# One fp32 row of mask bias, an earlier third projection, one scaling on ScalarE, and the waits of the front placed anew

**Profile.** One profiled execution on the slowest core, in us unless ns is written; L12 is line 12 of the kernel. 1 busy time (PEld: TensorE's weight loads), 2 busy tenths in 40 slices (PEclk: granted clock), 3 DMA queues, 4 the chain that ended last, 5 costly groups with the idle time before them and its releaser, 6 DMA issues.

```text
span 137.5 us, 2615 instructions; the slowest of 8 cores (133.6 to 137.5 us)
## 1 busy us (share of the span) xinstructions
PE 115.3 (84%) x811; PEld 87.6 (64%) x811; DVE 93.5 (68%) x356; ACT 72.2 (52%) x220; POOL 68.6 (50%) x75
## 2 busy tenths in 40 slices
PE   5958539988896388669599999999999998987992
PEld 2438224857375167548388877788877866666991
DVE  6597604684565982999988997777987797642421
ACT  3222670580112614065297766886667865856450
POOL 2270625098240730769698985959855790000200
PEclk9999965896599959999999999999999999999999
DMA  4599980000000000000000000000000000000011
GB/s 96 152 272 310 270 295 23 5 0 0 0 0 0 2 0 0 0 5 0 0 5 0 5 0 0 0 5 2 2 5 0 0 0 0 5 0 2 0 38 38
DMA packets 3609, 5.28 MB, mean 38 GB/s; under 512 B 1013, under 2 KB 2556, under 8 KB 3596
## 3 DMA queue, kind: packets, MB, share of 16 engines
q1 hardware_dynamic: 2956, 4.99, 12.4%
q10 hardware_dynamic: 608, 0.07, 0.4%
q0 software_dynamic: 32, 0.07, 0.2%
HBM read 4.86 MB, written 0.26 MB: 37 GB/s over the span
## 4 chain that ended last, share of the span: by engine, by line
PE 60%; DMA 10%; POOL 8%; DVE 8%; issue 6%; ACT 4%; ACTq 1%; SPq 1%; DVEq 0%; POOLq 0%
PE bank L1105 9%; PE bank L1073 7%; PE bank L1085 6%; DMA bias<-bias_part 6%; PE bank L1130 6%; PE bank L942 5%; POOL w_lo L625 4%; DMA x<-in_x_dram 4%; PE bank L1041 3%; PE bank L1034 3%; PE bank L1021 3%; PE bank L854 2%; PE bank L855 2%; PE bank L856 2%; PE bank L1090 2%
## 5 line engine op out<-in xcount | busy, mean ns | idle before, releaser
L654 POOL TENSOR_TENSOR rope_b<-rope_s,rope_tab 128x512 f32<-128x512 f32 x16 | 20.4, 1277 | 20.7 <-DVE rope_s L484 20.4
L663 POOL TENSOR_TENSOR qk<-rope_a,rope_b 128x512 f32<-128x512 f32 x15 | 19.2, 1281 | 2.4 <-DVE rope_a L487 1.3
L1073 PE MATMUL bank<-qk 64*128 64x128 f32 (+1 forms) x128 | 15.4, 361 | 4.4 <-DVE rope_a L487 2.6
L793 ACT ACTIVATE turned<-bank 128x512 f32<-128x512 f32 x32 | 17.4, 597 | 2.8 <-PE bank L1090 2.6
L610 POOL TENSOR_TENSOR rstd<-var_eps,minus_half 128x2 f32<-128x2 f32 x8 | 5.7, 710 | 23.6 <-DVE var_eps L330 23.6
L1105 PE MATMUL bank<-turned,val 128*64 128x256 f32 (+1 forms) x128 | 13.9, 337 | 3.4 <-DVE oT L532 1.7
L800 ACT ACTIVATE probs<-bank,nmax 128x128 f32<-128x128 f32 x32 | 11.8, 370 | 7.2 <-DVE nmax L505 7.2
L802 ACT ACTIVATE probs<-bank,nmax 128x256 f32<-128x256 f32 x32 | 15.4, 483 | 0.0
L1105 PEld LDWEIGHTS bank<-turned,val 128*64 128x64 f32 x128 | 8.2, 136 | 10.6 <-issue 8.5
L505 DVE CUSTOM_DVE_ANT_0 bank<-bank,causal 128x256 f32<-128x256 f32 x32 | 14.9, 465 | 0.0
L1085 PE MATMUL bank<-ident,probs 128*128 128x128 f32 x96 | 13.1, 273 | 0.0
(11 more groups left out here) (130 smaller groups left out, 278.4 us busy)
## 6 DMA issues: line engine op xcount, KB each, us to landing
w_attn<-in_w_attn_dram SPq DMA_DIRECT2D x3, 512.0 KB, 9.3
wmod<-in_wmod_dram SPq DMA_DIRECT2D x4, 192.0 KB, 4.6
w<-in_w_dram SPq DMA_DIRECT2D x2, 256.0 KB, 7.6
rope_tab<-in_rope_dram SPq DMA_DIRECT2D x1, 512.0 KB, 8.3
woT<-in_woT_dram SPq DMA_DIRECT2D x1, 512.0 KB, 10.5
x<-in_x_dram SPq DMA_DIRECT2D x2, 128.0 KB, 3.8
out_dram<-x SPq DMA_DIRECT2D x2, 128.0 KB, 1.7
m<-in_m_dram SPq DMA_DIRECT2D x1, 128.0 KB, 5.0
```

Of the source, the lines that this page charges most:

```text
L654: pool.tensor_tensor(rope_b[:, u % 2, :], rope_s[:, u % 2, :], rope_tab[:, 2:4, :].rearrange("p a t -> p (a t)"), ALU.mult)\
L663: pool.tensor_tensor(qk[:, u % QK_DEPTH, :], rope_a[:, u % 2, :], rope_b[:, u % 2, :], ALU.add)\
L793: act.activation(turned[:, h % 4, :], turn_bank(u, side)[:, :], ACT.Copy).then_inc(turned_out, 1)
L1073: last = pe.matmul(score_bank(h)[:, at], pair[:, queries], pair[:, keys], start=True, stop=True)
```

**Timings so far.**

- time, median of 2: 138.73 us (138.68 to 138.78)
- the profiled execution: 139.34 us, span of its slowest core 137.5 us
- busy of that span: TensorE 115.3 us, VectorE 93.5, ScalarE 72.2, GpSimd 68.6

**Computes.**

```python
h = _layernorm(x) * (1 + ca) + sa
x = x + ga * scan(h)                                  # SCAN
h = _layernorm(x) * (1 + cb) + sb                     # CHOOSE
mask_logits = einsum('bl,lxy->bxy', h @ m1, m2) + mb  # mb: 8 x 64, the mask bias
quant_mask = argmax(mask_logits, axis=-1)
relu = relu(einsum('ai,aji->aj', h, w1p[j, quant_mask]))
x = x + gb * (einsum('ai,aij->aj', relu, w2p[j, quant_mask]) + b2)
h = _layernorm(x) * (1 + ca1) + sa1                   # ATTEND
q, k, v = h @ wq.T, h @ wk.T, h @ wv.T                # 16 heads of 64, q and k rotated
x = x + ga1 * (softmax(causal(q k^T / 8)) v) @ wo.T
x = x + gb1 * low_rank_gelu(h)                        # GELU
```

**Patch.** The bias arrives as one fp32 row of 640 in row 0 of a zeroed tile, and the bias products use the fp32 ones matrix. The first weight is rounded ahead of ScalarE's load of the Exp table. GpSimd splits the third weight only after row 1's xn of the choice layer. On TensorE, row 1's first bias product moves into row 0's output product, which is cut in two halves; the third projection goes ahead of row 0's first value product, the second value product ahead of row 1's output product, the fourth projection ahead of the second scores. VectorE's order between the first rotation and the loop follows. Row 1's third scaling (of ATTEND) becomes rstd * x + shift on ScalarE, with shift = -mean * rstd made on GpSimd. The bias and output products of row 1 use another bank.

```diff
+FIRST_V_BANKS = (6, 3)
+FEED_Y = (1, 7)
...
+        bias = sb("bias", [P, BIAS_ROWS])
...
-            sp.dma_start(full(bias_rows), a["bias_rows"]).then_inc(s_bias, 16)
+            sp.wait_ge(cleared, 1)
+            sp.dma_start(bias[0:1, :], a["bias"]).then_inc(s_bias, 16)
...
-            dve.wait_ge(s_bias, 16)
-            for i in range(3):
-                dve.tensor_copy(bias_part[:, i, :], bias_rows[:, :]).then_inc(bias_split, 1)
-                if i < 2:
-                    dve.wait_ge(bias_split, 2 * i + 1)
-                    dve.tensor_tensor(bias_rows[:, :], bias_rows[:, :], bias_part[:, i, :], ALU.subtract)\
-                       .then_inc(bias_split, 1)
-                    dve.wait_ge(bias_split, 2 * i + 2)
...
             rotate_swap(1)
+            rotate_cos(1)
             add_turned(0)
-            rotate_cos(1)
+            rotate_swap(2)
             for half in range(2):
                 pick_hidden(1, half)
             row_max(0)
             row_max(1)
-            find_gate(ATTEND)
-            rotate_swap(2)
             rotate_cos(2)
-            apply_gate(CHOOSE, 1, bank[3][:, 0:T])
+            invert(0)
+            apply_gate(CHOOSE, 1, bank[FEED_Y[1]][:, 0:T])
             add_step(dve, CHOOSE, 1)
-            invert(0)
             row_max(2)
-            row_max(3)
             rotate_swap(3)
             rotate_cos(3)
+            row_max(3)
             next_stats(CHOOSE, 1)
+            dve.tensor_scalar(minus_mean[:, :], mean_var[:, ATTEND, NT:2 * NT, 0], -1.0, None, ALU.mult)\
+               .then_inc(negated, 1)
+            find_gate(ATTEND)
...
-                if u == 0:
-                    normalise(ATTEND, 1)
...
-            for i in range(3):
-                split_w_attn(i)
+            split_w_attn(0)
+            split_w_attn(1)
             find_rstd(CHOOSE, 1)
+            pool.wait_ge(each["xn"][1], nth("xn", CHOOSE))
+            split_w_attn(2)
             find_rstd(ATTEND, 0)
...
                 if u == 4:
                     find_rstd(ATTEND, 1)
+                    pool.wait_ge(negated, 1)
+                    pool.wait_ge(each["rstd"][1], nth("rstd", ATTEND))
+                    pool.tensor_tensor(shift[:, :], minus_mean[:, :], rstd[:, ATTEND, NT:2 * NT], ALU.mult)\
+                        .then_inc(shifted, 1)
+                if u == 1:
+                    pool.wait_ge(added_by_dve, 1)
                 times_sine(u)
...
-            act.wait_ge(bias_split, 5)
-            for i in range(3):
-                act.dma_start(bias3[i:i + 1, :].rearrange("o (c n) -> o c n", n=P), bias_part[:, i, :])\
-                   .then_inc(s_bias3, 16)
...
+            round_weights(0)
             act.activation(unused[:, :], ident[:, 0:1], ACT.Exp)
-            round_weights(0)
...
             for u in range(UNITS):
+                if u == 1:
+                    act.wait_ge(each["rstd"][1], nth("rstd", ATTEND))
+                    act.wait_ge(shifted, 1)
+                    for j in range(NT):
+                        last = act.activation(xn[:, 1, j, :], x[:, NT + j, :], ACT.Identity, bias=shift[:, j:j + 1],
+                                              scale=rstd[:, ATTEND, NT + j:NT + j + 1])
+                    last.then_inc(each["xn"][1], 1)
...
-                pe.matmul(bank[1 + 2 * r + j][:, :], ones3[:, :], bias3[:, 0:F], start=True, stop=False)
+                pe.matmul(bank[1 + 2 * r + j][:, :], ones[:, :], bias[:, 0:F], start=True, stop=False)
...
-            pe.wait_ge(s_bias3, 48)
+            pe.wait_ge(s_bias, 16)
...
-            feed_out(0)
+            pe.wait_ge(L[CHOOSE]["picked"][0], 2)
+            feed_bias(0)
+            pe.wait_ge(each["gated"][1], nth("gated", SCAN))
+            mask_bias(1, 0)
+            feed_out(0, 0)
             pe.wait_ge(uv_copied, 1)
             to_d_major(CHOOSE, 1, halves(bank[4]))
-            mask_bias(1, 0)
+            feed_out(0, 1)
             find_logits(1, 0)
...
             turn_hits(1, 1, 1)
+            project(2)
...
             first_v(0)
             find_first(1, (3, 4))
             scores(0)
-            feed_out(1)
+            pe.wait_ge(L[CHOOSE]["picked"][1], 2)
             first_v(1)
-            project(2)
-            pe.wait_ge(each["gated"][1], nth("gated", CHOOSE))
+            pe.wait_ge(L[CHOOSE]["hid"][1], 2)
+            feed_bias(1)
+            for half in range(2):
+                feed_out(1, half)
+            project(3)
+            pe.wait_ge(L[ATTEND]["v"][0], 2)
             scores(1)
-            project(3)
```

More of the change, by code:

```diff
@@ L32 @@
 FAR = 3e38
-FIRST_V_BANKS = (6, 7)
+FIRST_V_BANKS = (6, 3)
+FEED_Y = (1, 7)
 HIDDEN_BANKS = ((6, 7), (5, 7))
@@ L78, in program @@
         rope_tab = sb("rope_tab", [P, 4, T])
-        ones3 = sb("ones3", [P, P], BF16)
         filler = sb("filler", [P, 512], BF16)
@@ L96, in program @@
         ones = sb("ones", [P, P])
-        bias_rows = sb("bias_rows", [BIAS_ROWS // P, P])
-        bias_part = sb("bias_part", [BIAS_ROWS // P, 3, P], BF16)
-        bias3 = sb("bias3", [P, BIAS_ROWS], BF16)
+        bias = sb("bias", [P, BIAS_ROWS])
         m1T = sb("m1T", [P, D])
@@ L127, in program @@
         rstd = sb("rstd", [P, 4, TILES])
+        minus_mean = sb("minus_mean", [P, NT])
+        shift = sb("shift", [P, NT])
         xn = sb("xn", [P, ROWS, NT, D])
@@ L168, in program @@
         s_bias = sem("bias_rows_loaded")
-        s_bias3 = sem("bias_parts_spread")
         s_scan_w = sem("scan_output_weight_loaded")
@@ L192, in program @@
         bg_turned = sem("minus_bg")
-        bias_split = sem("bias_split_step")
         narrow = sem("bf16_constants")
@@ L226, in program @@
         oT_ps, oT_out, y_add = (sem(f"attend_{n}") for n in ("oT_ps", "oT", "y_add"))
+        negated = sem("attend_row1_minus_mean")
+        shifted = sem("attend_row1_shift")
         s_ps, nmax_done, exp_done, inverted, inv_done, turned_ps, turned_out = (
@@ L416, in _ @@
             dve.memset(ones[:, :], 0.0)
-            dve.memset(ones3[:, :], 0.0)
             dve.memset(bout[:, :], 0.0)
-            dve.memset(bias3[:, :], 0.0)
+            dve.memset(bias[:, :], 0.0)
             dve.memset(m1T[DH:, :], 0.0)
@@ L423, in _ @@
             dve.wait_ge(cleared, 1)
-            dve.memset(ones[0:1, :], 1.0)
-            dve.memset(ones3[0:3, :], 1.0).then_inc(consts_set, 1)
+            dve.memset(ones[0:1, :], 1.0).then_inc(consts_set, 1)
             dve.wait_ge(s_x[0], 16)
@@ L965, in find_first, with feed_bias, feed_out @@
                         last.then_inc(L[CHOOSE]["first"][r], 1)
-            def feed_out(r):
-                pe.wait_ge(L[CHOOSE]["picked"][r], 2)
-                pe.matmul(bank[1 + 2 * r][:, 0:T], ones3[:, :], bias3[:, F:F + D].unsqueeze(1).to_broadcast([P, NT, D]),
+            def feed_bias(r):
+                pe.matmul(bank[FEED_Y[r]][:, 0:T], ones[:, :], bias[:, F:F + D].unsqueeze(1).to_broadcast([P, NT, D]),
                           start=True, stop=False)
-                for c in range(FC):
-                    pe.wait_ge(L[CHOOSE]["hid"][r], c // 2 + 1)
+            def feed_out(r, half):
+                for c in (2 * half, 2 * half + 1):
+                    pe.wait_ge(L[CHOOSE]["hid"][r], half + 1)
                     for j in range(NT):
-                        last = pe.matmul(bank[1 + 2 * r][:, j * P:(j + 1) * P], hid[:, r, c, j * P:(j + 1) * P], w2[:, c, :],
+                        last = pe.matmul(bank[FEED_Y[r]][:, j * P:(j + 1) * P], hid[:, r, c, j * P:(j + 1) * P], w2[:, c, :],
                                          start=False, stop=(c == FC - 1 and j == NT - 1))
-                last.then_inc(each["y"][r], 1)
+                if half == 1:
+                    last.then_inc(each["y"][r], 1)
             pe.wait_ge(gate_copied, 8)
-            pe.wait_ge(s_bias3, 48)
+            pe.wait_ge(s_bias, 16)
             for j in range(NT):
@@ L1122, in project_out @@
                 pe.wait_ge(oT_out, u + 1)
+                if u == 0:
+                    pe.wait_ge(each["gated"][1], nth("gated", CHOOSE))
                 if p == 0 and r > 0:
@@ L1215 @@
         "woutT": i["L0_attn_Wout"].T,
-        "bias_rows": np.concatenate([i["L0_ffn_mb"].reshape(F), i["L0_ffn_b2"]]).reshape(-1, P),
+        "bias": np.concatenate([i["L0_ffn_mb"].reshape(F), i["L0_ffn_b2"]]).reshape(1, -1),
         "b2": i["L1_ffn_b2"].reshape(1, D),
```

**After the run.** The edit saved 4.8% of the run time.

The changed kernel takes 131.73 us at the median, where the kernel before took 138.77 us in the same comparisons: a ratio of 0.9518 (95% interval 0.9472 to 0.9564), 4.8% faster, some 6.7 us. The profiled execution took 131.95 us.

The account below looks back on a forecast made before the run. The prediction held the kernel bound by latency ahead of the attention loop and by a full TensorE within it. Its terms summed as 138.7 - 5.4 - 1.0 - 1.7 = 130.6; it predicted 130.5 us, range 127.0 to 134.0.

Parts of the forecast that it names:

- the middle: Between first projection and loop: the third projection ahead of the output product fills a wait, worth about 1 us.
- The bias row: Row 0's mask bias and logits in the front: fp32 products without split or spreading end at 20.0, not 24.0, saving 4 us.
- GpSimd's third split: In the front, placed behind row 1's xn, it helps bring xn to 28.5 from 33.90; this step counted 1.4 us.
- The whole front: Everything ahead of the attention's first projection, bias gain and row 1's earlier xn together: 5.4 us saved.
- Row 1's scaling on ScalarE: At the loop's start: VectorE freed of 2.63 us, TensorE's 1.67 us wait for oT counted as 1.7 us won.
- The loop only moves: The loop behind the scaling is full on TensorE, 30.00 of 30.00 us, and only shifts in time.
- The strongest way to end slower: Clock stays low: row 0's bias and logits win only 0.4, row 1's bias costs 1.2, ScalarE stalls 3 us: 142.5 us.

**Why the total came out close and three of its terms did not.**

The sum forecast was 138.7 - 5.4 - 1.0 - 1.7 = 130.6; measured were 131.73 us, 6.7 us less than before by the ratio. Direction and size held, but two terms were too large and one was far too small, and they offset each other. That the total came so close is luck. The stretches below are medians over the eight cores of a profiled execution where nothing else is said.

**Main cause: the middle, between the attention's first projection and the loop.** The prediction gave the earlier third projection 1 us, for filling a wait. This stretch fell from 15.07 us (5.77 from the first projection to the first scores, 7.64 to the second, 1.66 to the first transposes of probabilities) to 10.49, by 4.6 us. With the middle's order and banks put back alone the kernel took 137.83 us, beside 137.53 us of the kernel before: without this part nothing of the gain reached the slowest core. The failed step was to price the middle by the projection alone. Three things were missed:

- The clock. TensorE idled 2.59 us ahead of the first scores; when it took up work the granted clock fell to the low level (0.50 from 49 to 52 us, that is 1.2 GHz), and the output product behind it took 2.85 us instead of 1.95. Seven of eight cores of the kernel before show it, none of the kernel after; on the eighth, which waited as long and kept the high clock, the second scores came 6.03 us after the first instead of 7.64. With the old order and ten constant products filling that wait, the low clock was gone from there on all cores, the middle fell from the 15.55 us that it took with the old order put back to 13.92, and the kernel took 135.30 us, ratio 0.9835. So about 1.6 us of the 4.6 are the clock's.
- The second scores. In the old order they waited 1.72 us for VectorE's gating of row 1, which freed their bank, and VectorE came to it only after rotating the third projection, which itself stood behind the output product. The new order has no wait there. Putting the third projection alone back made the fourth wait 1.48 us for VectorE, the way to the second scores 2.06 us longer and the time 134.96 us.
- The first scores come 1.2 us sooner after the first projection: VectorE's second rotation step is ahead of its add, and GpSimd's second multiply now waits for that add, which took 0.68 us instead of 1.74 beside the multiply. With the third projection alone put back the scores still came early, 4.28 us after the first projection, so this gain is not the projection's; it was not put back alone.

**The bias row: 4 us forecast, 0.4 to 1.7 measured.** The prediction expected row 0's bias and logits to run back to back at 1.8 us each instead of waiting for the spread parts and running at the low clock, and they did, at 1.88 us each. Two steps failed.

- The price was read on one core, the slowest. There the end of row 0's logits came 8.34 us after row 1's scan gate product before the change, and 4.13 on the slowest core after it. But over the eight cores the wait for the parts was 1.04 to 3.22 us, two cores ran the logits at the high clock (1.88 us instead of 3.62), and the median fell only from 6.44 to 4.13.
- The local gain was carried to the end undiminished. With the bias put back into three bf16 parts row 0's logits ended 2.5 us later, the front (from that gate product to the first projection) took 1.45 us more, and the kernel took 132.09 us: 0.4 us more by the medians, 1.7 by the ratios to the kernel before (0.9639 against 0.9518). The fp32 products give time back: row 1's two are on TensorE's path through the front, which is full there (5.00 of 5.00 us busy from 26 to 31 on the slowest core), and the first takes 1.02 us where the bf16 one took 0.38, 1.86 to 1.92 on the three cores where it met the low clock.

**GpSimd's third split: 1.4 us forecast, 2.2 measured.** The prediction had row 1's rstd, and so its xn, behind two whole splits on GpSimd. The mechanism was right, the size too small. With the third split ahead of that rstd again, TensorE waited 2.02 us for xn, the front grew by 2.2 us and the kernel took 133.71 us. The forecast time of xn, 28.5, was met within 0.5 us (28.97); counted from row 1's scan gate product, as the cores start apart, it is 12.2 us against 12.8.

**The whole front: 5.4 us forecast, 2.4 measured by the cores' medians (23.76 to 21.38), 4.7 on the slowest core of each kernel (27.13 to 22.44).** The prediction read its rows on a core whose front was 3.1 us longer than that of any other. Its two parts do not add up either: undoing the one took back 1.45 us and undoing the other 2.2, more than 2.4 together. Each needs the other: with the third split early, all else that is new in the front, the bias row with it, brought only 0.2 us (23.76 to 23.55), and with the bias in parts the rest brought 0.9 (to 22.83). The earlier rounding and the moved bias product of row 1 were not put back alone.

**Row 1's scaling on ScalarE: 1.7 us forecast, nothing measured.** The failed step was to count the idle time of TensorE behind VectorE's scaling (1.67 us) as won while noting that ScalarE might wait. It does: 3.16 us, for a shift that GpSimd makes only after its rotation of the fourth unit, a gate's sign and the rstd. The wait of 1.67 us did go, as the loop's first output (oT) came 8.1 us after the first transposes of probabilities instead of 9.0. But two other waits of TensorE took its place: 1.25 us for VectorE's spread of the reciprocals (inv_wide), which came 6.8 us after those transposes instead of 5.2, and 0.49 us for ScalarE's probabilities, which stand behind the late scaling. The product that had waited for oT came 9.9 us after them instead of 9.5. With the scaling back on VectorE inv_wide was late too (6.5 us), and the kernel took 130.86 us, ratio 0.9547 (0.9462 to 0.9631) against 0.9518.

**The loop only moves: nearly held.** From the first to the fourth transposes it took 15.28 us before and 15.66 after, and from there to the end 64.35 and 64.81: 0.8 us lost in all. What made the second part longer was not found.

The strongest way to end slower was, in the prediction, a low clock on the long bias products and logits and a ScalarE that stalls 3 us. Both ingredients appeared, one product at 1.86 us and a stall of 3.16, but the low clock was the old order's burden more than the new one's: all eight cores of the kernel before show a spell of it between 9 and 60 us, four of the kernel after.

The Trainium skill, page "TensorE: Matmul & The Clock Gate", section "What's actually happening", describes two clock levels and a default that is the low one, released by activity. The trace agrees: stretches at 1.00 and at 0.50 or 0.51 of full speed, and filling one idle wait kept the high one. Three falls straight after 2.00 of 2.00 us of busy time, described at the end, stay unexplained.

**What to carry to other kernels.**

Price a wait of TensorE by what runs behind it too: here the clock that fell after a wait of 2.6 us cost another 1.6. Before a term counts a wait as won, look for the wait that ends next: here TensorE's 1.67 us for one input became 1.25 and 0.49 us for two others. A local gain reaches the end only if the next link in line moves too: with the third split early, the shorter logits and all else in the front brought 0.2 us. And take the price of a wait from all cores: the slowest one had waited 3.22 us where another waited 1.04.

**What was not expected of the hardware.**

- The low clock is a lottery by core. In the kernel after, four cores of one execution show none, and their stretch from row 1's scan gate product to the first projection is 20.8 to 20.9 us; three cores with a spell of it between 25 and 31 us take 22.4 to 22.7. On all three TensorE was busy for 2.00 of 2.00 us just before the clock fell. All eight cores had waited the same 0.66 or 0.67 us for VectorE's scan shortly before; what tipped these three was not found.
- An fp32 scaling of 128 x 128 on VectorE takes about 0.3 us with GpSimd idle (0.60 for two). In the loop two took 2.63 us in the kernel before, and 1.90 us with the scaling back on VectorE in the new order, beside a multiply and an add of GpSimd and ending within 0.1 us of the add's end. The Trainium skill, page "SBUF — State Buffer", section "SBUF: two separate sides", says that VectorE and GpSimd share a port pair which, where VectorE's operation needs it, whoever starts first holds for the whole instruction; these rows agree, with 1.26 to 1.28 us for each of GpSimd's two operations.
